# Scan loop of the first layer: TensorE sums the former unit's state ahead of the experts' products

## The chip, the core and the metric

The kernel runs as one program on one core of a Trainium2 chip. The metric is the device time of a run in microseconds. The core has five engines that run side by side and meet only at semaphores: TensorE (PE, with its weight loads shown apart as PEld), VectorE (DVE), ScalarE (ACT), GpSimd (POOL) and SyncE (SP, which here issues the DMAs). Each engine works off its own instructions in the order in which the program gives them.

## The reference, cut to what matters

The reference is four layers, each `x + attn(norm(x)) * silu(ffn(norm(x)))`, on 2 sequences of 1024 tokens with 128 channels. The change lies in layer 0, whose two halves are computed together:

```
# attention half: a selective scan, 256 channels, 16 states a channel
def step(h, inp):
    dt_s, B_s, C_s, x_s = inp
    dA = jnp.exp(dt_s[..., None] * A)
    h = h * dA + (dt_s * x_s)[..., None] * B_s[:, None, :]
    y = jnp.einsum('bds,bs->bd', h, C_s)
    return (h, y)

# feed-forward half: 8 experts of three 128x128 products each, on every token
h = relu(einsum('bsd,edo->ebso', x, w1) + b1)
h = relu(einsum('ebso,eop->ebsp', h, w2) + b2)
y = relu(einsum('ebso,eop->ebsp', h, w3) + b3)
v = einsum('ebso,bse->eo', y, w_tok)      # weighed by the router, summed over tokens
```

## The kernel before, in words

Channels lie on the 128 partitions, time along the free dimension. The scan is cut into 64 *units* `u`: a sequence, one of two blocks of 128 channels, and one of 16 states. A unit is one pass over 1024 time steps. The experts are cut into 32 *items* `q`: one expert on one block of 512 tokens. One item goes with two units. All of it is one loop over the units, written out on each engine; nothing but the order in the code and the semaphores sets what runs when.

In unit `u` the engines do this (the names in italics are used below):

- TensorE: *spread(u+1)* (L400, two bf16 products) puts the row of B of the next unit on all partitions, in PSUM. It waits for *drive(u)*, which reads the same PSUM banks. *sum(u-1)* (L409) adds the state of the unit before, times C, into a PSUM accumulator, by two fp32 products with the identity; in the trace each such product is two MATMUL records, so a sum is four. It waits for *state(u-1)*. And there are the experts' products: in an odd unit the second product of item `q = u//2`, *f2(q)* (L639); in an even unit the first product of item `q = u/2`, *f1(q)* (L644), and then the third of the item before, *f3(q-1)* (L648).
- VectorE: *drive(u)* (L582) multiplies by the spread row, then *scan(u)* (L585) runs the recurrence.
- ScalarE: *decay(u)* (L487), the exponential that scan(u) reads, into one pair of PSUM banks; it waits for scan(u-1), which reads the same banks. Behind it come the activations of the experts: in an odd unit *r1(q)* (L658) after f1(q) and *r3(q-1)* (L663) after f3(q-1); in an even unit *r2* (L669) after f2, and a sum over the weighed result (L672). Once in 16 units, *sum_out* (L482) takes the accumulator out.
- GpSimd: *state(u)* (L605) multiplies the scan's result by C. In an odd unit it first does *weigh* (L677), which multiplies r3's result by the router's weights:

```
for u in range(len(UNITS)):
    if u % 2 and u >= 3:
        f0_weigh_pool(pool, u // 2 - 1)
    pool.wait_ge(m0["scan"], u + 1)
    pool.wait_ge(c_in[u % 3], 16 * (u // 3 + 1))
    pool.tensor_tensor(HS[u % 4], HS[u % 4], CB[u % 3], ALU.mult).then_inc(m0["state"], 1)
...
def f0_weigh_pool(pool, q):
    pool.wait_ge(f0["r3"], q + 1)
```

So in an odd unit `u = 2q+1` GpSimd does weigh(q-1) before state(u), and weigh(q-1) waits for r3(q-1), which ScalarE does in the same unit, from f3(q-1), which TensorE did in unit `u-1`. SyncE loads the rows of C, up to three units ahead, and the router's weights.

Of the kernel before, what the change touches and what calls it, by code (L numbers as in the profile page):

```python
# [106 lines left out]
def build(nc, a, out, upto=4):  # L107

    ctx = ExitStack()
    with ctx:  # L110
# [72 lines left out]
        def blk(t, k):  # L183
            return t[:, k * BL:(k + 1) * BL]
# [43 lines left out]
        def norm_pe(pe, r, src, ready=None, ready_at=0, use=None):  # L228


            def var(k):
                pe.wait_ge(norm["square"], NB * r + k + 1)
                if k >= 2:
                    pe.wait_ge(norm["log"], NB * r + k - 1)
                pe.matmul(ps[:, 2 + k % 2, :], ones_d[:, :], sq[:, k % 2, :], start=True, stop=True).then_inc(norm["var"], 1)

            for k in range(NB):
                if ready is not None:
                    pe.wait_ge(ready, ready_at + k + 1)
                if k >= 2:  # L240
                    pe.wait_ge(norm["centred"], NB * r + k - 1)
                pe.matmul(ps[:, k % 2, :], ones_d[:, :], blk(src, k), start=True, stop=True).then_inc(norm["mean"], 1)
                if k >= 1:
                    var(k - 1)
                if use is not None and k >= 2:
                    pe.wait_ge(norm["out"], NB * r + k - 1)
                    use(k - 2)
            var(NB - 1)
            if use is not None:
                for k in (NB - 2, NB - 1):  # L250
                    pe.wait_ge(norm["out"], NB * r + k + 1)
                    use(k)
# [110 lines left out]
        def l0_pe(pe):  # L363
            pe.wait_ge(load["weights"], 16 * len(FIRST))
            norm_pe(pe, 2, X1, m0["dve"], m0["scaled"])
            pe.wait_ge(f0["rt_out"], 1)
            for k in range(NB):
                pe.wait_ge(norm["out"], NB * 2 + k + 1)
                for m in range(2 * MI):
                    n = 2 * MI * k + m  # L370
                    if n >= 4:
                        pe.wait_ge(m0["act"], m0["evac"] + n - 3)
                    pe.matmul(ps[:, 4 + m, :], W["in_proj"][:, m * P:(m + 1) * P], blk(H0, k),
                              start=True, stop=True).then_inc(m0["pe"], 1)
            for k in range(NB):
                b, h = divmod(k, NB // BATCH)
                pe.wait_ge(m0["act"], m0["xs"] + MI * (b + 1))
                if k >= 2:
                    pe.wait_ge(m0["act"], m0["xd_out"] + k - 1)
                    pe.wait_ge(m0["c_out"], k - 1)  # L380
                    pe.wait_ge(m0["dve"], m0["bc"] + k - 1)
                for part, (c0, c1) in enumerate(((0, DR), (DR, DR + 2 * DS))):
                    for m in range(MI):
                        mm = pe.matmul(ps[0:c1 - c0, 2 * (k % 2) + part, :],
                                       W["x_proj"][:, m * (DR + 2 * DS) + c0:m * (DR + 2 * DS) + c1],
                                       XS[:, MI * b + m, h * BL:(h + 1) * BL], start=(m == 0), stop=(m == MI - 1))
                    mm.then_inc(m0["pe"], 1)
            for k in range(NB):
                pe.wait_ge(m0["act"], m0["xd_out"] + k + 1)
                for m in range(MI):  # L390
                    n = MI * k + m
                    if n >= 4:
                        pe.wait_ge(m0["dve"], m0["delta"] + n - 3)
                    pe.matmul(ps[:, 4 + n % 4, :], W["dt_proj"][:, m * P:(m + 1) * P], blk(dt_low, k),
                              start=True, stop=True).then_inc(m0["pe"], 1)

            def spread(u):
                b, _, n = UNITS[u]
                for h in range(2):
                    mm = pe.matmul(ps[:, BMM + h, :], sel[:, n, :], parts[:, b * SEQ + h * BL:b * SEQ + (h + 1) * BL], start=True, stop=True)  # L400
                mm.then_inc(m0["b_mm"], 1)

            def add_up(u):
                b, m, n = UNITS[u]
                if n == 0 and u:
                    pe.wait_ge(m0["act"], m0["sum_out"] + MI * b + m)
                pe.wait_ge(m0["state"], u + 1)
                for h in range(2):
                    mm = pe.matmul(ps[:, YACC + h, :], ident[:, :], HS[u % 4][:, h * BL:(h + 1) * BL],  # L409
                                   start=(n == 0), stop=(n == DS - 1))  # L410
                mm.then_inc(m0["ysum"], 1)

            pe.wait_ge(m0["dve"], m0["bc"] + NB)
            pe.wait_ge(const["ready"], 3)
            spread(0)
            pe.wait_ge(load["pooled"], 16 * len(POOLED))
            for u in range(len(UNITS)):
                if u + 1 < len(UNITS):
                    pe.wait_ge(m0["drive"], u + 1)
                    spread(u + 1)  # L420
                f0_experts_pe(pe, u)
                if u >= 1:
                    add_up(u - 1)
            add_up(len(UNITS) - 1)
            f0_experts_pe(pe, len(UNITS))
            pe.wait_ge(f0["r3"], E * NB)
            for k in range(NB):
                b, h = divmod(k, NB // BATCH)
                pe.wait_ge(m0["dve"], m0["ygate"] + MI * (b + 1))
                for m in range(MI):  # L430
                    mm = pe.matmul(ps[:, k, :], W["out_proj"][:, m * P:(m + 1) * P],
                                   XS[:, MI * b + m, h * BL:(h + 1) * BL], start=(m == 0), stop=(m == MI - 1))
                mm.then_inc(m0["pe"], 1)
# [200 lines left out]
        def f0_experts_pe(pe, u):  # L634

            q, half = divmod(u, 2)
            if half:
                pe.wait_ge(f0["r1"], q + 1)
                pe.matmul(ps[:, EX, :], weight("f2", q), r1[q % 2], start=True, stop=True).then_inc(f0["h2"], 1)  # L639
                return  # L640
            if q >= 1:
                pe.wait_ge(f0["r2"], q)
            if q < E * NB:
                pe.matmul(ps[:, EX, :], weight("f1", q), blk(XN, q % NB), start=True, stop=True).then_inc(f0["h1"], 1)  # L644
            if q >= 1:
                if q >= 2:
                    pe.wait_ge(f0["r3"], q - 1)
                pe.matmul(ps[:, EY, :], weight("f3", q - 1), r2[(q - 1) % 2], start=True, stop=True).then_inc(f0["h3"], 1)  # L648
# [1205 lines left out]
        @block.tensor  # L1854
        def _(pe):
            pe.wait_ge(const["ready"], 1)
            pe.wait_ge(load["x"], 16 * NB)
            norm_pe(pe, 0, X)
            f0_pe(pe)
            l0_pe(pe)  # L1860
            f0_mix_pe(pe)
            if upto >= 2:
                l1_pe(pe)
            if upto >= 3:
                l2_pe(pe)
                f2_pe(pe)
            if upto >= 4:
                l3_pe(pe)
                f3_pe(pe)
# [106 lines left out]
```

## Time and profile before

| | us |
|---|---|
| three runs, median (lowest to highest) | 1351.88 (1346.26 to 1352.38) |
| the profiled execution's own time | 1346.07 |
| its span, first to last instruction | 1344.3 |
| first scan starts / last scan ends | 156.0 / 382.0 |
| busy in the span: PE, DVE, ACT, POOL | 1169.9, 972.0, 798.7, 549.8 |

The loop that the change touches fills some 226 us of the span, a sixth. The page's busy shares are means over all four layers, so they say little of it; the rows below are of the loop alone. A matmul's end is modelled: its record reaches a little into the next one's, so starts are the better measure of how fast TensorE goes on. "[0.44 <-ACT ssum L669]" behind a row is the time that the engine sat idle before it, and what ended that.

### The profile page before, as it was taken

The page shows a single profiled execution, that of the slowest core. Times are in us where ns is not written, and L with a number is a line of the kernel's source. Part 1 is how long each engine was busy: PE and PEld are TensorE (multiplying, and loading weights), DVE is VectorE, ACT ScalarE, POOL GpSimd, SP SyncE. Part 2 cuts the span into 40 slices and gives each one's busy share as a digit, 9 for nine tenths or more (in the row PEclk, how much of TensorE's full clock was granted, in tenths as well). Part 3 has the DMA queues.
Part 4 walks back from the last instruction along what each step waited for, and adds up shares of the span by engine and source line. Part 5 has one row for each costly group of instructions (what it writes and reads, how often), then busy time and mean ns, then how long its engine had stood idle before and what let it go on. Part 6 is the DMA issues. An engine that isn't in the chain of part 4 may idle for free.

```text
span 1344.3 us, 14496 instructions
## 1 busy us (share of the span) xinstructions
PE 1169.9 (87%) x4978; PEld 617.1 (46%) x4978; DVE 972.0 (72%) x1393; ACT 798.7 (59%) x1097; POOL 549.8 (41%) x291
## 2 busy tenths in 40 slices
PE   5677599999988798999658999999999999797888
PEld 1231144444433343444435666666566666432554
DVE  4557899999986435325668999999899999623353
ACT  4454666666645324222657888888888888534542
POOL 8000288888850655453002545445445454500000
PEclk8879599999998899999869999999999999998999
DMA  3000255555531211111000000000000000000000
GB/s 117 0 2 8 94 183 189 180 191 182 187 129 68 70 34 39 39 41 28 0 2 14 21 15 15 21 14 21 15 14 21 15 15 15 1 0 0 1 1 32
DMA packets 30825, 68.35 MB, mean 51 GB/s; under 512 B 6072, under 2 KB 11736, under 8 KB 30488
## 3 DMA queue, kind: packets, MB, share of 16 engines
q1 hardware_dynamic: 30752, 67.43, 15.4%
q8 instruction: 40, 0.66, 0.2%
q14 instruction: 33, 0.27, 0.1%
HBM read 65.18 MB, written 1.44 MB: 50 GB/s over the span
## 4 chain that ended last, share of the span: by engine, by line
DVE 38%; PE 38%; ACT 17%; issue 5%; POOL 1%; DMA 0%; DVEq 0%; POOLq 0%; SPq 0%; ACTq 0%
DVE work L585 10%; DVE work L1412 6%; DVE work L1431 5%; ACT ps L487 5%; PE ps L880 5%; PE ps L1066 4%; PE ps L896 3%; PE ps L888 3%; ACT work L1273 3%; DVE yd L1476 3%; ACT work L1268 3%; PE ps L1107 2%; DVE work L1479 2%; PE ps L1675 1%; PE ps L1575 1%
## 5 line engine op out<-in xcount | busy, mean ns | idle before, releaser
L1540 POOL TENSOR_TENSOR ssum<-ssum,rs 128x1024 f32<-128x1024 f32 x32 | 77.1, 2408 | 221.3 <-DVE work L1412 219.0
L585 DVE TENSOR_TENSOR_SCAN work<-ps,work 128x1024 f32<-128x1024 f32 x64 | 146.6, 2290 | 8.8
L605 POOL TENSOR_TENSOR work<-work 128x1024 f32<-128x1024 f32 x43 | 102.5, 2383 | 116.7 <-DVE work L585 116.7
L1412 DVE SCALAR_TENSOR_TENSOR work<-work,w_t 128x1024 f32<-128x1024 f32 x96 | 123.3, 1285 | 24.2 <-ACT work L1273 21.9
L870 POOL TENSOR_TENSOR work<-work,ssum 128x1024 f32<-128x1024 f32 x32 | 77.0, 2406 | 127.7 <-DVE work L955 79.3
L409 PE MATMUL ps<-work,ident 128*128 128x512 f32 x256 | 123.0, 604 | 2.5 <-POOL work L605 2.4
L955 DVE TENSOR_TENSOR work<-work,ps 128x512 f32<-128x512 f32 x64 | 43.9, 687 | 109.4 <-PE ps L888 109.2
L487 ACT ACTIVATE ps<-work,A 128x1024 f32<-128x1024 f32 x64 | 71.6, 1119 | 83.3 <-DVE work L585 81.8
L934 ACT ACTIVATE work<-ps 128x512 f32<-128x512 f32 x64 | 38.1, 597 | 131.2 <-PE ps L880 131.2
L1548 POOL TENSOR_TENSOR yd<-yd,work 128x896 f32<-128x896 f32 x32 | 67.1, 2096 | 69.7 <-DVE work L1479 69.7
L1455 DVE SCALAR_TENSOR_TENSOR work<-work,ps 128x64 f32<-128x64 f32 x384 | 79.3, 275 | 6.2
L409 PEld LDWEIGHTS ps<-work,ident 128*128 128x128 f32 x256 | 49.0, 193 | 66.6 <-issue 55.2
L1431 DVE TENSOR_TENSOR work<-ps,work 128x512 f32<-128x512 f32 x128 | 79.2, 680 | 0.0
L582 DVE TENSOR_TENSOR work<-work,ps 128x1024 f32<-128x1024 f32 x64 | 76.5, 1196 | 0.4 <-PE ps L400 0.3
L1551 POOL TENSOR_TENSOR work<-yd,work 128x1024 f32<-128x1024 f32 x32 | 75.5, 2359 | 2.5
L1464 DVE SCALAR_TENSOR_TENSOR work<-work 128x1024 f32<-128x1024 f32 x64 | 75.3, 1218 | 0.0
L1291 ACT ACTIVATE work<-ps 128x512 f32<-128x512 f32 x128 | 72.8, 596 | 1.8 <-PE ps L1083 1.5
L1072 PE MATMUL ps<-work,w_t 128*128 128x512 f32 x128 | 62.1, 609 | 9.5 <-ACT work L1268 9.5
L1130 PE MATMUL ps<-work,wo_t 128*128 128x512 f32 x128 | 64.9, 631 | 2.6 <-POOL work L1551 2.6
L880 PE MATMUL ps<-work 128*128 128x512 f32 x128 | 66.2, 643 | 1.1 <-ACT work L934 1.1
L1122 PEld LDWEIGHTS ps<-work 128*64 128x64 f32 x1024 | 55.3, 137 | 24.9 <-issue 24.9
L1107 PE MATMUL ps<-work 128*128 128x128 f32 x448 | 63.7, 282 | 2.9 <-DVE work L1431 0.5
(342 smaller groups left out, 2604.4 us busy)
## 6 DMA issues: line engine op xcount, KB each, us to landing
work<-bc_rows SPq DMA_DIRECT2D x43, 512.0 KB, 3.6
yd<-bc_rows SPq DMA_DIRECT2D x21, 512.0 KB, 3.7
rs<-w_rows SPq DMA_DIRECT2D x32, 256.0 KB, 3.4
ssum<-share_rows SPq DMA_DIRECT2D x32, 256.0 KB, 3.0
w_t<-in_tile_w SPq DMA_DIRECT2D x32, 195.5 KB, 2.4
work<-in_w SPq DMA_DIRECT2D x1, 2048.0 KB, 8.0
shared<-in_f SPq DMA_DIRECT2D x3, 512.0 KB, 5.8
work<-in_x SPq DMA_DIRECT2D x4, 256.0 KB, 3.5
```

The costliest lines, as they stand in the source:

```text
L409: mm = pe.matmul(ps[:, YACC + h, :], ident[:, :], HS[u % 4][:, h * BL:(h + 1) * BL], start=(n == 0), stop=(n == DS - 1))
L487: act.activation(pair(DABANK), in_halves(DL[:, MI * b + m, :]), ACT.Exp, scale=A[:, m * DS + n:m * DS + n + 1]).then_inc(m0["decay"], 1)
L582: dve.tensor_tensor(h, DX[:, MI * b + m, :], flat_pair(BMM), ALU.mult).then_inc(m0["drive"], 1)
L585: dve.tensor_tensor_scan(h, flat_pair(DABANK), h, 0.0, ALU.mult, ALU.add).then_inc(m0["scan"], 1)
L605: pool.tensor_tensor(HS[u % 4], HS[u % 4], CB[u % 3], ALU.mult).then_inc(m0["state"], 1)
L870: pool.tensor_tensor(hid[n % NH], hid[n % NH], share_bc[n % len(share_bc)].unsqueeze(1).to_broadcast([P, 2, BL]), ALU.mult).then_inc(f1["w ...
L880: pe.matmul(ps[:, GATE_BANK[m], :], W["w13"][:, c:c + P], blk(XN, k), start=True, stop=True).then_inc(f1["gate"], 1)
L1107: mm = pe.matmul(four(MID + k)[:, c % 4, :], BT[:, b * TB + c, :], HDD[:, c * P:(c + 1) * P], start=True, stop=True)
L1412: c = dve.scalar_tensor_tensor(HC[u], HP[:, tap:tap + SEQ], par(u, "taps", tap), HC[u], ALU.mult, ALU.add)
L1431: dve.tensor_tensor(heads(dst)[:, chunks], ps[:, FRONT + k, :].rearrange("p (c h q) -> p c h q", h=2, q=P2), bc3, ALU.mult).then_inc(done, 1)
L1455: part = dve.scalar_tensor_tensor(ST[:, c, cols], ST[:, c - 1, cols], CDEC[:, b * TB + c, 2 * t + h:2 * t + h + 1], four(MID + k)[:, c % 4 ...
L1540: pool.tensor_tensor(ssum[:, b, :], ssum[:, b, :], rs[:, :, :].rearrange("p k t -> p (k t)"), ALU.add).then_inc(m2["ss"], 1)
```

## The change

In the loop over the units, TensorE does sum(u-1) behind spread(u+1) and ahead of the experts' products of unit `u`; before, it did it behind them. Nothing is added or taken away, and the other engines' programs are the same.

```diff
                 if u + 1 < len(UNITS):
                     pe.wait_ge(m0["drive"], u + 1)
                     spread(u + 1)
-                f0_experts_pe(pe, u)
                 if u >= 1:
                     add_up(u - 1)
+                f0_experts_pe(pe, u)
             add_up(len(UNITS) - 1)
             f0_experts_pe(pe, len(UNITS))
             pe.wait_ge(f0["r3"], E * NB)
```

TensorE's program in units 2 and 3 before, with what each instruction waits for (m0_drive is raised by drive, m0_state by state, f0_r1 and f0_r2 by the experts' activations):

```order
L400 MATMUL ps<-parts,sel 128x512 [waits m0_drive]
L400 MATMUL ps<-parts,sel 128x512
L644 MATMUL ps<-work,shared 128x512 [waits f0_r2]
L648 MATMUL ps<-ssum,shared 128x512
L409 MATMUL ps<-work,ident 128x512 [waits m0_state]
L409 MATMUL ps<-work,ident 128x512
L400 MATMUL ps<-parts,sel 128x512 [waits m0_drive]
L400 MATMUL ps<-parts,sel 128x512
L639 MATMUL ps<-ssum,shared 128x512 [waits f0_r1]
L409 MATMUL ps<-work,ident 128x512 [waits m0_state]
L409 MATMUL ps<-work,ident 128x512
```

In an even unit f1 and f3 (L644, L648) stand between the spread and the sum, in an odd unit f2 (L639). The same two units now:

```order
L400 MATMUL ps<-parts,sel 128x512 [waits m0_drive]
L400 MATMUL ps<-parts,sel 128x512
L409 MATMUL ps<-work,ident 128x512 [waits m0_state]
L409 MATMUL ps<-work,ident 128x512
L644 MATMUL ps<-work,shared 128x512 [waits f0_r2]
L648 MATMUL ps<-ssum,shared 128x512
L400 MATMUL ps<-parts,sel 128x512 [waits m0_drive]
L400 MATMUL ps<-parts,sel 128x512
L409 MATMUL ps<-work,ident 128x512 [waits m0_state]
L409 MATMUL ps<-work,ident 128x512
L639 MATMUL ps<-ssum,shared 128x512 [waits f0_r1]
```

The pair of L409 that waits for m0_state moved from behind the experts' products to ahead of them, in both kinds of unit.

## Rows read from the trace of the kernel before

**Rows 1.** Windows, the loop at full clock: us, PE, PEld, DVE, ACT, POOL busy, clock, DMA.
```profile
164.00:384.00 220.00, 218.97 (x558) 92.09 (x557) 211.06 (x125) 145.71 (x219) 183.38 (x94) 1.00 0.52 180
```

**Rows 2.** Chain of waits, one unit of the loop: start us, us, what.
```profile
177.65 2.30 DVE work L585
179.97 1.13 ACT ps L487
```

**Rows 3.** Timeline, units 56 and 57: start us, us, engine, line, operation.
```profile
354.88 2.29 DVE L585 TENSOR_TENSOR_SCAN work<-ps,work 128x1024 f32<-128x1024 f32 x1
...
355.44 1.12 PE L644 MATMUL ps<-work,shared 128*128 128x512 f32 x2
...
356.40 1.02 PE L648 MATMUL ps<-ssum,shared 128*128 128x512 f32 x2
...
357.26 1.88 PE L409 MATMUL ps<-work,ident 128*128 128x512 f32 x4
...
358.83 0.68 ACT L663 ACTIVATE w_t<-ps,vec 128x512 f32<-128x512 f32 x1
358.97 0.60 PE L400 MATMUL ps<-parts,sel 96*128 96x512 bf16 x2
...
359.58 1.27 POOL L677 TENSOR_TENSOR w_t<-w_t,rs 128x512 f32<-128x512 f32 x1
...
360.27 1.88 PE L409 MATMUL ps<-work,ident 128*128 128x512 f32 x4
...
360.81 2.36 POOL L605 TENSOR_TENSOR work<-work 128x1024 f32<-128x1024 f32 x1
...
361.97 2.29 DVE L585 TENSOR_TENSOR_SCAN work<-ps,work 128x1024 f32<-128x1024 f32 x1
361.98 0.60 PE L400 MATMUL ps<-parts,sel 96*128 96x512 bf16 x2
```

**Rows 4.** Waits in the loop: who for whom, us in total, times, longest.
```profile
PEld ps L400 <- DVE work L582: 20.5, 49, 2.2
...
PEld ps L644 <- ACT ssum L669: 9.4, 23, 0.4
PEld ps L409 <- POOL work L605: 5.5, 21, 0.5
```

**Rows 5.** Timeline, GpSimd at the loop's start: state(1) and state(3).
```profile
161.88 2.36 POOL L605 TENSOR_TENSOR work<-work 128x1024 f32<-128x1024 f32 x1 [1.18 <-DVE work L585]
...
169.14 2.37 POOL L605 TENSOR_TENSOR work<-work 128x1024 f32<-128x1024 f32 x1
```

**Rows 6.** Timeline, the loop's end, from state(63) on.
```profile
381.41 0.69 ACT L669 ACTIVATE ssum<-ps,vec 128x512 f32<-128x512 f32 x1 [0.64 <-PE ps L639]
...
382.08 3.32 POOL L605 TENSOR_TENSOR work<-work 128x1024 f32<-128x1024 f32 x1
...
385.45 0.30 PEld L409 LDWEIGHTS ps<-work,ident 128*128 128x128 f32 x2 [3.19 <-POOL work L605]
...
388.46 1.53 PE L648 MATMUL ps<-ssum,shared 128*128 128x512 f32 x2
...
388.70 1.02 ACT L482 ACTIVATE work<-ps 128x1024 f32<-128x1024 f32 x1 [5.83 <-PE ps L409]
...
390.03 0.69 ACT L663 ACTIVATE w_t<-ps,vec 128x512 f32<-128x512 f32 x1 [0.30 <-PE ps L648]
...
390.79 1.72 POOL L677 TENSOR_TENSOR w_t<-w_t,rs 128x512 f32<-128x512 f32 x1 [5.39 <-ACT w_t L663]
...
391.31 2.29 DVE L588 SCALAR_TENSOR_TENSOR work<-work,vec 128x1024 f32<-128x1024 f32 x1
```

**Rows 7.** Windows of later stages, columns as in Rows 1.
```profile
500.00:520.00 20.00, 17.91 (x48) 8.22 (x47) 10.05 (x15) 8.06 (x11) 11.42 (x7) 1.00 0.13 44
1280.00:1300.00 20.00, 17.45 (x96) 11.73 (x96) 10.80 (x28) 8.55 (x21) 0.00 (x0) 1.00 0.01 1
```

**Rows 8.** Timeline of TensorE in those stages: one idle time of each.
```profile
510.50 1.16 PE L795 MATMUL ps<-wks,work 128*128 128x128 f32 x8 [2.09 <-DVE work L843]
...
1286.06 1.80 PE L1675 MATMUL ps<-work 128*128 128x128 f32 x14 [0.55 <-DVE work L1726]
```

## The prediction, made before the changed kernel ran

> **What bounds the kernel now.** I read the windows of the loop first, then the chain of waits, the timeline of one pair of units, the waits in total, and last the loop's two ends. Between 164 and 384 us TensorE shows 218.97 us busy of 220, at a clock of 1.00 [rows 1], which looks like the bound. The chain says otherwise: it runs scan, decay, scan, decay, with no TensorE in it [rows 2]. Scan(u) frees the PSUM banks, decay(u+1) fills them in 1.13 us, the next scan takes 2.30; with the hand-offs a unit is 3.54 us, and a pair, from the scan at 354.88 to the one at 361.97, is 7.09 [rows 3]. A modelled end reaches into the next matmul, so I take TensorE's own work from starts [rows 3]: f1 0.86 (0.96 less 0.10, see below), f3 356.40 to 357.26 0.86, a sum 357.26 to 358.97 1.71, spread and f2 together 358.97 to 360.27 1.30, the second sum 360.27 to 361.98 1.71, the other spread 0.44. That is 6.88 us of 7.09: not the bound, but 0.21 us from it. That it comes back early is seen in its waits for drive, 49 times and 20.5 us, and for r2, 23 times and 9.4 us [rows 4]. For state it waits 5.5 us in all [rows 4]: the experts' products fill the time in which GpSimd makes the state.
>
> **The change, step by step.** No instruction is added, removed or resized, on any queue. What moves is one wait: sum(u-1), with its wait for state(u-1), stands ahead of f1, f3 or f2, so these now wait too, and everything that waits for them.
>
> First the wait itself. State(57) starts at 360.81 and takes 2.36, so it is there at 363.17; TensorE starts the spread of unit 58 at 361.98 and needs 0.44 for it, to 362.42 [rows 3]. Sum(57), now next, would stand 0.75 us. Against that the wait for r2 goes, since r2 will be there by the end of a sum of 1.71: 0.10 us a pair of the matmuls' time (the 9.4 us are idle time of the weight loads, which mostly lies beside a running matmul). Were this all, TensorE's 6.88 plus 0.75 would be 7.63 a pair.
>
> But the wait feeds itself. Who waits for f3? ScalarE's r3; GpSimd's weigh waits for r3; and state of the odd unit is queued behind weigh on GpSimd. So there is now a ring with two units a turn: state(57) lets sum(57) go, then f1 and f3 of unit 58, then r3 and weigh of unit 59, then state(59). Before, sum(57) stood behind f3 of its unit, and the ring closed only over four units. A turn of the ring, each term from starts where engines go on without a break, from ends where another engine waits:
>
> - GpSimd's state to TensorE's weight load: 385.45 less 385.40 (382.08 + 3.32), 0.05 [rows 6]
> - a weight load that can't be done ahead, since it waits too: f1 after its wait shows 1.12 us and f3 without one 1.02, so 0.10 [rows 3]
> - the sum 1.71, f1 0.86, f3 to its end 1.02 [rows 3]
> - TensorE to ScalarE: 390.03 less 389.99 (388.46 + 1.53), 0.04 [rows 6]
> - r3 0.68 [rows 3]; ScalarE to an idle GpSimd, 390.79 less 390.72 (390.03 + 0.69), 0.07 [rows 6]
> - weigh to the start of state behind it, 359.58 to 360.81, 1.23; state 2.36 [rows 3]
>
> The sum is 8.12 us, against 7.09 for scan and decay, 6.88 for TensorE and about 5.95 (2.36 twice and 1.23) for GpSimd. The longest ring sets the pace: a pair becomes 8.12 us, 1.03 more.
>
> How many turns: from state(1), which starts at 161.88, to state(63), at 382.08, are 31 turns; before they took 220.2 us, 7.10 each [rows 5, 6]. Now 31 times 8.12 is 251.7, so **+31.5 us**. Three smaller terms. At the first turn TensorE is still warming up; its 1.71, 0.86 and 0.86 would cost up to 3.4 more at half the clock, of which the first turn before shows only 0.16 (161.88 to 169.14 is 7.26 [rows 5]); I take +1. In units 17, 33 and 49 sum(u-1) also waits for sum_out, which is queued behind r3: r3, sum_out 1.02 [rows 6], sum, f2 and a spread come to some 0.25 us more than the ring's way by weigh and state, three times: +0.8. At the loop's end sum_out is over at 389.72, but VectorE only reaches the last block at 391.31 [rows 6]; VectorE's earlier blocks start from scan(63), which in the new order is done a good while before state(63), so up to 1.6 us of the delay is given back: -1. In all **+32 us**.
>
> The other edits in this move cost nothing that I can find: the spread keeps its place behind drive, and is late for drive(u+1) only where the ring already has delayed the unit; the buffers of states come free with the sums, which are now earlier in their unit; the loads of C are issued from state and have the same distance to it.
>
> The profiled execution took 1346.07 us, of which 1344.3 are span; 32 more is 1378. It is the fast end of the three runs shown (1346.26, 1351.88, 1352.38). The stretch behind the loop starts later but is not changed. As I can't know which of the two levels the next runs take, I go from the middle, 1349, and predict **1381 us**.
>
> **The rivals.**
>
> *No change: the delay is absorbed.* GpSimd idles 1.14 us a pair (7.09 less 5.95), more than the 0.75 that sum(57) waits, and a delay that came once would vanish there. For that, f3 would have to get past the waiting sum. At the loop's end f3(31) was ready when r2 was, at 382.10 (381.41 + 0.69), while the sum before it stood until 385.45; f3 started at 388.46, behind the sum [rows 6]. So matmuls don't overtake, and the delay comes in each turn. It would give 1346 to 1352. Chance 0.07.
>
> *Faster: TensorE is the bound after all.* It is busy 99.5% of the window [rows 1], and the 9.4 us for r2 [rows 4] go, as a sum stands in front. Were all of these on the path, the loop would be 9.4 us shorter: 1336.7. It decides at the point where state(u-1) is there when the spread ends; in unit 58 it is 0.75 us late even by the times of before, and the chain has no TensorE [rows 2, 3]. Chance 0.03.
>
> *Much slower: the clock falls.* TensorE goes from no idle time to 1.2 us in each 8.12 (8.12 less 6.88), 85% busy. At 1.2 GHz its 6.88 become 13.8 a pair. If it were there half of the time, a pair would be about 10.9, +118 us, 1464. Against it: two later stages at 18 and 17.5 busy of 20 us show a granted clock of 1.00, that is 2.4 GHz [rows 7], with a gap of 2.09 us in one and gaps like 0.55 again and again in the other [rows 8]. Chance 0.05. A rule speaks for this rival: the Trainium skill, in "TensorE: Matmul & The Clock Gate", section "A second HAM failure mode: psum-queue depth-cycling", tells of a kernel in which TensorE "micro-idles between MM groups frequently enough that HAM oscillates", that is, short stops that come again and again suffice to switch the clock back and forth. By that the pace would be this rival's; the two stages agree with the short stops, not with the fall, so I keep it small.
>
> **How the numbers follow.** The forecast has 0.85. Its own bounds: if the hand-offs, the drain of f3 (1.02 less 0.86) and the exposed weight load overlap where I add them, a turn is 7.70, +19 us, with the last small term 1364 from the lower base. If every pair pays the 0.25 of the units with sum_out, a turn is 8.37, +39, and with the warm-up up to 3 from the upper base 1394. So the range is 1364 to 1394; it holds nearly all of the forecast's 0.85 and leaves the three rivals out. About 0.5%, 6.8 us, is what a measurement of this kernel can tell from no change, since its three runs are spread by 6.1 us. Slower has the forecast and the clock: 0.90. Same has the first rival, 0.07; faster 0.03.
>
> **What would show it.** Right: a scan-to-scan distance of two units of 8.1 us; TensorE idle about 1.1 us before the sums of odd units, released by GpSimd; GpSimd idle about 2.2 us (8.12 less 5.95) before each weigh, released by r3; the clock at 1.00; the last scan's end near 414 in place of 382; in the chain, GpSimd and TensorE in the place of scan and decay. Wrong: weigh still starting right behind the state before it, or pairs of 7.1 us (first rival), pairs below 7.09 (second), a clock below 0.9 within the loop (third), or pairs near 7.6: the wait without the ring.

## The result, and the profile after

The changed kernel takes 1380.87 us (median of four runs, 1380.70 to 1386.10) beside 1350.85 for the kernel before (1346.26 to 1352.38). The ratio is 1.0237, 95% interval 1.0202 to 1.0273: slower, by 27 to 37 us.

The profiled execution after took 1386.1 us, span 1384.4. From the first scan's start to the last one's it is 255.5 us (157.8 to 413.3), where it was 223.7 (156.0 to 379.7): +31.8 us within the loop. The two profiled executions are 40 us apart. Of the other 8 about 1 lies in the loop's end and the rest in code that wasn't touched; the last section comes back to that.

The window of the loop after (us, then PE, PEld, DVE, ACT, POOL busy with counts, granted clock, DMA share and GB/s), beside [rows 1]:

```profile
164.00:416.00 252.00, 221.39 (x556) 91.99 (x555) 214.25 (x125) 147.25 (x217) 181.68 (x92) 1.00 0.46 159
```

TensorE was busy 218.97 of 220 us and now is 221.39 of 252, 88%. DVE fell from 96 to 85%, POOL from 83 to 72%: no engine is full any more. The clock stayed at 1.00.

The timeline of one pair of units after, all engines, only the instructions of the ring and the scans (answers to [rows 3]):

```profile
377.33 2.35 POOL L605 TENSOR_TENSOR work<-work,yd 128x1024 f32<-128x1024 f32 x1
...
379.73 1.98 PE L409 MATMUL ps<-work,ident 128*128 128x512 f32 x4 [0.99 <-POOL work L605]
...
380.75 2.29 DVE L585 TENSOR_TENSOR_SCAN work<-ps,work 128x1024 f32<-128x1024 f32 x1 [0.22 <-ACT ps L487]
...
381.55 1.02 PE L644 MATMUL ps<-work,shared 128*128 128x512 f32 x2
...
382.40 1.02 PE L648 MATMUL ps<-ssum,shared 128*128 128x512 f32 x2
...
383.46 0.69 ACT L663 ACTIVATE w_t<-ps,vec 128x512 f32<-128x512 f32 x1 [0.17 <-PE ps L648]
...
384.23 1.27 POOL L677 TENSOR_TENSOR w_t<-w_t,rs 128x512 f32<-128x512 f32 x1 [2.24 <-ACT w_t L663]
...
385.46 2.35 POOL L605 TENSOR_TENSOR work<-work 128x1024 f32<-128x1024 f32 x1
...
387.86 1.99 PE L409 MATMUL ps<-work,ident 128*128 128x512 f32 x4 [0.99 <-POOL work L605]
...
388.88 2.29 DVE L585 TENSOR_TENSOR_SCAN work<-ps,work 128x1024 f32<-128x1024 f32 x1 [0.22 <-ACT ps L487]
```

Read it as a ring. State of an odd unit ends at 379.68; the sum starts 0.05 later; f1 at 381.55, f3 at 382.40, ending at 383.42; r3 0.04 later; r3 ends at 384.15, weigh starts at 384.23; the next odd unit's state starts at 385.46 and ends at 387.81; 0.05 later the next sum. From sum to sum and from scan to scan it is 8.13 us. Wherever the ring goes over to another engine, that engine had stood idle, and the bracket names the step before as what ended it; f1, f3 and state follow on their own engine without a break. That is what a closed ring of waits looks like.

The waits in total over the loop after (who for whom, us, times, longest), beside [rows 4]:

```profile
POOL w_t L677 <- ACT w_t L663: 67.4, 31, 2.2
ACT ssum L658 <- PE ps L644: 55.8, 31, 2.0
...
PEld ps L409 <- POOL work L605: 41.4, 28, 1.5
...
PE ps L409 <- POOL work L605: 27.1, 28, 1.0
DVE work L582 <- PE ps L400: 22.5, 28, 0.9
```

The weight loads of the sum waited 5.5 us for state before and wait 41.4 now; the waits of f1 for r2, 9.4 us before, are gone from the list. New in it is GpSimd, which waits 67.4 us for r3. Scan and decay now wait at several places for work that the ring holds back; these waits follow from it and don't set the pace.

The chain of waits after, one turn (start us, us, what), beside [rows 2]:

```profile
381.99 2.20 issue
...
384.23 0.08 POOL w_t L677
384.31 1.15 issue
385.46 2.15 POOL work L605
387.61 0.15 issue
387.77 2.36 POOL work L605
```

Scan and decay are gone from it. It runs along GpSimd, with "issue" where GpSimd waits or its work isn't put down to one instruction; this view did not follow the ring over to TensorE and ScalarE. The brackets of the timeline did.

GpSimd at both ends of the loop, timeline after, state(1), state(3) with state(4) in one row, and state(63), beside [rows 5, 6]:

```profile
163.70 2.35 POOL L605 TENSOR_TENSOR work<-work 128x1024 f32<-128x1024 f32 x1 [1.18 <-DVE work L585]
...
173.03 4.66 POOL L605 TENSOR_TENSOR work<-work 128x1024 f32<-128x1024 f32 x2
...
418.01 3.33 POOL L605 TENSOR_TENSOR work<-work 128x1024 f32<-128x1024 f32 x1
```

State(1) to state(63) is 254.3 us where it was 220.2.

### The profile page after: what moved, and what is told of

It reads as the page before. It is cut to its first block, busy times and chain, and to the rows that moved or that the text cites. A ratio compares the mean times of both kernels' runs of the same rounds, so it can differ in the third digit from the quotient of the medians.

```text
span 1384.4 us, 14496 instructions
## 1 busy us (share of the span) xinstructions
PE 1177.5 (85%) x4978; PEld 620.0 (45%) x4978; DVE 975.8 (70%) x1393; ACT 801.7 (58%) x1097; POOL 549.5 (40%) x291
## 4 chain that ended last, share of the span: by engine, by line
PE 37%; DVE 25%; issue 13%; POOL 12%; ACT 12%; DMA 1%; POOLq 0%; DVEq 0%; SPq 0%; ACTq 0%
POOL work L605 11%; DVE work L1412 6%; DVE work L1431 5%; PE ps L880 4%; PE ps L1066 4%; PE ps L896 3%; PE ps L888 3%; ACT work L1273 3%; DVE yd L1476 3%; ACT work L1268 3%; PE ps L1107 2%; DVE work L1479 2%; PE ps L235 2%; PE ps L1675 1%; PE ps L1575 1%
## 5 line engine op out<-in xcount | busy, mean ns | idle before, releaser
L585 DVE TENSOR_TENSOR_SCAN work<-ps,work 128x1024 f32<-128x1024 f32 x64 | 146.6, 2291 | 15.4 <-ACT ps L487 10.7
L409 PE MATMUL ps<-work,ident 128*128 128x512 f32 x256 | 126.6, 617 | 33.7 <-POOL work L605 30.0
L409 PEld LDWEIGHTS ps<-work,ident 128*128 128x128 f32 x256 | 46.5, 192 | 86.9 <-POOL work L605 45.0
L677 POOL TENSOR_TENSOR w_t<-w_t,rs 128x512 f32<-128x512 f32 x32 | 41.2, 1289 | 72.8 <-ACT w_t L663 72.8
```

The source lines that it names most:

```text
L585: dve.tensor_tensor_scan(h, flat_pair(DABANK), h, 0.0, ALU.mult, ALU.add).then_inc(m0["scan"], 1)
```

## The experiments

Two theories went into them. The ring: one wait of TensorE closes a ring over GpSimd and ScalarE, and the longest ring sets the pace. The rival: each moved sum costs a stall of its own on TensorE, and such stalls add. All were timed against the kernel before in the same rounds. "Pair" is the distance of two scans two units apart, in the steady part of the loop.

| | pair: expected by the ring, measured | first to last scan | ratio to before (95%) |
|---|---|---|---|
| before | 7.09 | 223.7 | |
| changed | 8.12, 8.13 | 255.5 | 1.0237 (1.0202 to 1.0273) |
| e1: only even units | 8.1, 8.14 | 254.6 | 1.0269 (1.0242 to 1.0296) |
| e2: only odd units | 7.47, 7.49 | 239.3 | 1.0115 (1.0096 to 1.0133) |
| e3: sum of two units ago | 7.09, 7.09 | 228.0 | 1.0066 (1.0050 to 1.0082) |
| e4: half a weigh | 7.5, 7.59 | 241.8 | 1.0123 (1.0102 to 1.0145) |
| e5: f1, sum, f3 | 7.27, 7.28 | 230.5 | 1.0071 (1.0057 to 1.0085) |
| e6: f3, sum, f1 | 7.86, 7.87 | 246.9 | 1.0191 (1.0168 to 1.0214) |
| e7: e6, r3 first | 7.48, 7.49 | 234.9 | 1.0098 (1.0084 to 1.0111) |

No interval contains 1: every variant is slower than before, e2 to e5 and e7 by less than 2%. The totals lie above what was expected of them in every run, by 1.6 to 4.2 us: by the medians e1 to e7 are 35.2, 15.4, 8.8, 17.0, 10.5, 25.6 and 13.7 us over before, where 31, 12, at most 5, 14, at most 7, 24 and 12 stood. The argument rests on the pairs; a total also holds the loop's two ends and the code around it.

**e1, the change in even units only.**

```diff
+                if u % 2:
+                    f0_experts_pe(pe, u)
                 if u >= 1:
                     add_up(u - 1)
-                f0_experts_pe(pe, u)
+                if u % 2 == 0:
+                    f0_experts_pe(pe, u)
```

> Half of the change: the sum stands ahead of the experts' products in even units only (ahead of f1 and f3), in odd units behind f2 as before. Ring theory: the ring of state, sum, f1, f3, r3 and weigh lies wholly in what moved in the even units, so all of the loss stays: a pair of units at 8.1 us, about 31 us over the kernel before. Rival, each moved sum costs its own stall, and the odd units have their share: a pair near 7.6 us, about 16 us over before.

The scans of two even units (timeline):

```profile
371.82 2.29 DVE L588 TENSOR_TENSOR_SCAN work<-ps,work 128x1024 f32<-128x1024 f32 x1
...
379.96 2.29 DVE L588 TENSOR_TENSOR_SCAN work<-ps,work 128x1024 f32<-128x1024 f32 x1
```

A pair is 8.14 us: this half alone makes the whole loss, as the ring says. The rival's 7.6 is out.

**e2, the change in odd units only.** As e1, with `u % 2` and `u % 2 == 0` exchanged.

> The other half: the sum stands ahead of f2 in odd units only, in even units behind f1 and f3 as before. Ring theory: the ring through GpSimd is open again, and the 8.1 us a pair are gone; but f2 now ends right before the next unit's spread and f1, which waits for r2 of it, so a smaller ring on TensorE and ScalarE should show: f2 1.02, hand-off 0.03, r2 0.69, 0.05 and 0.10 for the wait, f1 0.86, f3 0.86, two sums of 1.71, a spread 0.44, in all 7.47 a pair, about 12 us over before, with TensorE waiting for r2 and not for state. Rival, shares that add: what the even half leaves of the whole loss, about 1 us if that half shows 31, 16 if it shows 16. Rival, no cost at all in odd units: 7.09 a pair, the time of before.

TensorE and ScalarE around f2 (L642 here), r2 (L672) and f1 (L647), timeline:

```profile
372.81 1.12 PE L647 MATMUL ps<-work,shared 128*128 128x512 f32 x2 [0.34 <-ACT ssum L672]
...
378.50 1.02 PE L642 MATMUL ps<-ssum,shared 128*128 128x512 f32 x2
...
379.56 0.69 ACT L672 ACTIVATE ssum<-ps,vec 128x512 f32<-128x512 f32 x1 [1.64 <-PE ps L642]
...
380.30 1.13 PE L647 MATMUL ps<-work,shared 128*128 128x512 f32 x2 [0.34 <-ACT ssum L672]
```

From f1 to f1 it is 7.49 us. The bracket shows what it waits for: not state but r2, of an f2 that stands only a spread ahead of it. So the odd half has a price too, by a ring of its own, and the halves don't add: the two ratios come to +36 and +16 us on 1348.5, together 52, and the whole change costs 32. With both halves in place only the longer ring is felt. The rival of shares that add, about 1 us here after e1 had shown the whole loss, is out, and so is no cost at all. From first to last scan e2 is 15.6 us over before, of which its longer pairs make some 12.6; most of the rest is at the three places where the accumulator is taken out, with two steps of 4.2 us each in place of 3.7. The expectation had left those out.

**e3, the changed order, but the sum of two units ago.**

```diff
-                if u >= 1:
-                    add_up(u - 1)
+                if u >= 2:
+                    add_up(u - 2)
                 f0_experts_pe(pe, u)
+            add_up(len(UNITS) - 2)
             add_up(len(UNITS) - 1)
```

> The changed order, but the sum is of two units ago (u-2 in place of u-1), so that its state is there long before. Nothing else moves; the four state buffers and all products stay as they are. Ring theory: the wait goes, the ring opens, scan and decay are the bound again: 7.09 a pair and the time of before within 5 us. Rival, the place of the products behind the sum costs by itself (f3 later in its unit, whatever the wait): a pair stays above 7.5 us and the loss above 12 us.

The pairs are 7.09 us: the order itself costs nothing, the wait does. The time is another matter: 8.8 us over before by the medians, where at most 5 were expected. 4.3 us of them are in the loop: four steps from scan to scan are 1.1 to 1.2 us longer than the rest, one at the start (where before had lost 0.4, too) and three where the accumulator is taken out. The first of the three (timeline; L483 is sum_out, L488 decay, L586 the scan):

```profile
219.95 1.88 PE L409 MATMUL ps<-work,ident 128*128 128x512 f32 x4
...
221.87 1.02 ACT L483 ACTIVATE work<-ps 128x1024 f32<-128x1024 f32 x1 [1.47 <-PE ps L409]
...
222.79 1.11 ACT L488 ACTIVATE ps<-work,A 128x1024 f32<-128x1024 f32 x1
...
224.00 2.29 DVE L586 TENSOR_TENSOR_SCAN work<-ps,work 128x1024 f32<-128x1024 f32 x1 [1.33 <-ACT ps L488]
```

Sum(15) now comes a unit later, sum_out waits 1.47 us for it, and the next decay is queued behind sum_out. The expectation had left that out. The other 4 to 5 us are not in the loop's rows. Between the profiled executions, which are 8.9 us apart, 1.9 of them lie ahead of the first scan and 1.7 right behind the loop: there the last eight products of the layer's output (L432) take 5.40 us, where before they took 3.70, and the granted clock is 0.63 from 401 to 404 us, where before it was 1.00 from 395 to 398.6. What made these two differ stays open.

**e4, the changed kernel with half a weigh.**

```diff
-            pool.tensor_tensor(r3, r3, wbc[q % 2], ALU.mult).then_inc(f0["pooled"], 1)
+            pool.tensor_tensor(r3[:, 0:BL // 2], r3[:, 0:BL // 2], wbc[q % 2][:, 0:BL // 2], ALU.mult).then_inc(f0["pooled"], 1)
```

> The changed kernel, where GpSimd's weigh multiplies only 256 of the 512 columns; the other half of the experts' results stays unweighed. Ring theory: weigh is a term of the ring, so its half, an estimate of 0.6 us from the 1.23 of the full one, comes off every turn: 7.5 a pair, about 18 us faster than the changed kernel, 14 slower than before. Rival, TensorE's stall before the sum is the price and GpSimd, idle 2.2 us a pair, is no bound: no change, 8.1 a pair and 32 over before.

The line of weigh (ns min, median, max), and two scans of the timeline:

```profile
L677 POOL TENSOR_TENSOR w_t<-w_t,rs x32: 727/733/1631, 173.6 to 412.1; 128x256 f32<-128x256 f32 x32
```

```profile
374.60 2.29 DVE L585 TENSOR_TENSOR_SCAN work<-ps,work 128x1024 f32<-128x1024 f32 x1
...
382.19 2.29 DVE L585 TENSOR_TENSOR_SCAN work<-ps,work 128x1024 f32<-128x1024 f32 x1
```

Half the columns take 0.73 us, not 0.6 less than 1.27 as estimated but 0.54, and the pair falls from 8.13 to 7.59, by the same 0.54. An instruction on an engine that is idle for more than 2 us of each pair gives back all of what it is shortened by. The rival, by which GpSimd can't matter, is out.

**e5, f1 ahead of the sum and f3 behind it, and e6, the other way round.** In both the odd units are as before. The third argument of `f0_experts_pe` says which of f1 and f3 it does; that part of the edit is not shown.

```diff
+                # e5: "1" and "3"; e6: "3" and "1"
+                if u % 2:
+                    f0_experts_pe(pe, u)
+                else:
+                    f0_experts_pe(pe, u, "1")
                 if u >= 1:
                     add_up(u - 1)
-                f0_experts_pe(pe, u)
+                if u % 2 == 0:
+                    f0_experts_pe(pe, u, "3")
```

> In even units the sum stands between f1 and f3: spread, f1, sum, f3. In odd units it is behind f2, as before. Ring theory: the ring goes through sum and f3 alone, without f1: 0.05, 0.10, sum 1.71, f3 1.02, 0.04, r3 0.69, 0.07, weigh 1.23, state 2.36, in all 7.27 a pair, 0.18 over scan and decay; 4 to 7 us over before, since the loop first uses up its slack. Rival, f3 behind a sum that waits for state is enough for the loss: 8.1 a pair and 30 us over.

> In even units f3 stands ahead of the sum and f1 behind it: spread, f3, sum, f1. In odd units the sum is behind f2, as before. Ring theory: f3 no longer waits for the sum, but r3 still does, since ScalarE does r1 ahead of it and r1 waits for f1: 0.05, 0.10, sum 1.71, f1 1.02, 0.04, r1 0.59 to the start of r3, r3 0.69, 0.07, weigh 1.23, state 2.36, in all 7.86 a pair, about 24 us over before. Rival, only TensorE's order of sum and f3 makes the ring: it is open, 7.09 a pair and the time of before.

Two scans of e5 (timeline):

```profile
376.16 2.29 DVE L590 TENSOR_TENSOR_SCAN work<-ps,work 128x1024 f32<-128x1024 f32 x1
...
383.44 2.29 DVE L590 TENSOR_TENSOR_SCAN work<-ps,work 128x1024 f32<-128x1024 f32 x1
```

7.28 us: the ring without f1, where the rival had 8.1. By time it is 10.5 us over before, more than the 4 to 7 expected; from first to last scan it is 6.8. Another 2.2 are in the loop's end, where the first addition of the layer's output starts 17.4 us after the last scan's start and not 15.2 as before; only the last 1.5 us are outside.

One turn of e6 (timeline; L649 is f1, L663 r1, L668 r3, L682 weigh, L590 the scan):

```profile
382.25 2.29 DVE L590 TENSOR_TENSOR_SCAN work<-ps,work 128x1024 f32<-128x1024 f32 x1 [0.72 <-ACT ps L492]
...
386.68 1.02 PE L649 MATMUL ps<-work,shared 128*128 128x512 f32 x2
...
387.74 0.69 ACT L663 ACTIVATE ssum<-ps,vec 128x512 f32<-128x512 f32 x1 [2.04 <-PE ps L649]
...
388.33 0.68 ACT L668 ACTIVATE w_t<-ps,vec 128x512 f32<-128x512 f32 x1
...
389.09 1.27 POOL L682 TENSOR_TENSOR w_t<-w_t,rs 128x512 f32<-128x512 f32 x1 [1.96 <-ACT w_t L668]
...
390.12 2.29 DVE L590 TENSOR_TENSOR_SCAN work<-ps,work 128x1024 f32<-128x1024 f32 x1 [0.72 <-ACT ps L492]
```

7.87 us. Here f3 is ahead of the sum and had long been done, yet weigh still waits 1.96 us for r3 (2.24 in the changed kernel), since r3 is queued on ScalarE behind r1, and r1 waits for f1. A ring closes through a queue as well as through data.

**e7, as e6, with r3 ahead of r1 on ScalarE.**

```diff
             if half:
-                if q < E * NB:
-                    ...  # r1(q)
                 if q >= 1:
                     ...  # r3(q-1)
+                if q < E * NB:
+                    ...  # r1(q)
                 return
```

> As e6_f3_sum_f1, and ScalarE does r3 ahead of r1 in odd units. Ring theory: the ring through GpSimd is open, so the 7.86 a pair go; what is left is f1 behind the sum, whose r1 the f2 of the next unit waits for behind one spread: f1 1.02, 0.04, r1 0.69, 0.05 and 0.10, f2 0.86, sum 1.71, spread 0.44, f3 0.86, sum 1.71, in all 7.48 a pair, about 12 us over before, with TensorE's waits on r1 and GpSimd's weigh without a long wait. Rival, the ring through ScalarE's order was not it: 7.86 a pair as in e6_f3_sum_f1.

Two scans, and f2 (L644) behind r1 (L668 here), timeline:

```profile
372.64 2.29 DVE L590 TENSOR_TENSOR_SCAN work<-ps,work 128x1024 f32<-128x1024 f32 x1
...
380.13 2.29 DVE L590 TENSOR_TENSOR_SCAN work<-ps,work 128x1024 f32<-128x1024 f32 x1
```

```profile
378.33 0.69 ACT L668 ACTIVATE ssum<-ps,vec 128x512 f32<-128x512 f32 x1 [1.64 <-PE ps L649]
...
379.07 0.30 PEld L644 LDWEIGHTS ps<-ssum,shared 128*128 128x128 f32 x2 [0.84 <-ACT ssum L668]
379.07 1.12 PE L644 MATMUL ps<-ssum,shared 128*128 128x512 f32 x2 [0.34 <-ACT ssum L668]
```

With no change on TensorE against e6, the exchange of two activations takes a pair from 7.87 to 7.49 us and the kernel from 1372 to 1360. What is left is the next ring, f1 to r1 to f2. So the step through ScalarE's order was the one that held e6.

None of these orders comes below the kernel before, whose pair is that of scan and decay.

## Why the prediction was right

The bound of before: scan and decay, with TensorE near but not on the path. The chain shows it, and e3, with TensorE's wait gone and the rest of the new order in place, is back at 7.09 us a pair. No run made scan or decay shorter, so it is not shown that a pair would then be shorter too.

The ring: its turn was forecast at 8.12 us and is 8.13 in the steady part. Its terms, read from the rows above: hand-off 0.05, sum with the exposed load 1.82, f1 0.85, f3 1.02, hand-off 0.04, r3 0.69, hand-off 0.08, weigh to state 1.23, state 2.35; none is off by more than 0.01. e1 places it in the even units, e4 shows that GpSimd's weigh is a term of it at full weight, e5 takes f1 out of it and finds 0.85 us less, and e6 and e7 show the term on ScalarE.

The smaller terms: the first turn, forecast at +1, is 9.33 us (163.70 to 173.03), 1.2 over a regular one. The size is right, the way to it is not: the prediction put it at the ring's own products at half the clock, and these ran at full clock, 1.71 us from sum(1) to f1 and 0.86 from f1 to f3. It is sum(0) that ran at a granted clock of 0.50, from 162.57 until f2 followed at 166.10; with f2 and a spread behind it, sum(1) started at 167.40, 1.35 us after the end of state(1) and not 0.05, which is the 1.2 once the 0.10 of an exposed weight load is taken off (timeline after):

```profile
162.57 3.69 PE L409 MATMUL ps<-work,ident 128*128 128x512 f32 x4 [0.30 <-POOL work L605]
...
167.40 1.88 PE L409 MATMUL ps<-work,ident 128*128 128x512 f32 x4
```

From state(1) to state(63) the loop grew by 34.1 us; 31 turns of 8.13 less 7.10 are 31.9, the first turn adds 1.2, so about 1.0 is left for the three units with sum_out, where 0.8 was forecast. The loop's end: VectorE's first addition of the layer's output (L595) starts 34.7 us later than before, 32.9 of that since the first scan, so it gave back 1.2 of the 34.1, where 1 was forecast. Its row before and its row after:

```profile
394.87 1.28 DVE L595 TENSOR_TENSOR work<-ps,work 128x512 f32<-128x512 f32 x2
```

```profile
429.55 0.67 DVE L595 TENSOR_TENSOR work<-ps,work 128x512 f32<-128x512 f32 x1
```

The sum, +32, against +32.9 in the profile for loop and end together, and 1.0237 times 1350, +32, by the ratio. That the median came out at 1380.87 by a forecast of 1381 has some luck in it: the middle of two levels of before was a guess, and the twenty runs of before lie between 1345.37 and 1352.38 us with no gap of 2 us among them: they don't show two levels.

The rivals. The delay was not absorbed: GpSimd's idle time went into the wait before weigh. TensorE was not the bound of before: in e3 its weight loads wait for r2 only 1.0 us in all (L645 is f1, L670 r2), and the pair is no shorter:

```profile
PEld ps L645 <- ACT ssum L670: 1.0, 3, 0.3
```

The clock did not fall: 1.00 over the window with stops of 0.99 us in each 8.13, so the two stages of [rows 7, 8] were the better guide here. The prediction missed one thing without harm: the odd half has a ring of 7.49 us, hidden below the longer one; its text held that nothing else in the move cost anything. Two of its signs came out in part: TensorE's stop before the sum of an odd unit is 0.99 us, where about 1.1 stood, and the chain names GpSimd but not TensorE.

## What to carry to other kernels

When a wait is moved ahead of other work in one engine's queue, follow that work through the other engines until it comes back to what the wait is for. If it does, add the durations and hand-offs around the ring and divide by the rounds of the loop that it spans: the longest such ring is the pace, and idle time on its engines does not shorten it. Rings don't add up, so undoing half of such a change may give back nothing (e1) or about half (e2), and the queue order of an engine off the path can be a link like any data. A cheap cure is to wait for something older, as e3 does; what is queued behind the older result, such as sum_out, should then move with it, which no run here tried.

## What the runs showed of the hardware that had not been expected

Pairs inside the loop came out within 0.1 us of sums of rows in every kernel, but code that none of the kernels touches differs by some us between the nine profiled executions: the first scan starts at 154.7 to 159.2 us, and what follows the last scan's start, whose first 15 to 18 us alone belong to the loop's end, takes 964.6 (before) to 971.1 us (changed). The kernel before has the least of the nine, and only one profile, so whether the edits have a share in this stays open. The last few us of a total can't be put down to the edit by one profile.

One place of it is seen between the two profiles, in the stage some 250 us behind the loop, which starts 35.6 us later after the change. Window and one line of products, before (columns as in the first window above, and as in the timelines):

```profile
650.00:660.00 10.00, 9.52 (x46) 6.41 (x46) 5.98 (x19) 4.45 (x8) 1.80 (x1) 0.83 0.00 0
```

```profile
655.47 8.81 PE L1191 MATMUL ps<-work,shared 128*128 128x512 f32 x16
```

and after, the window moved by the 35.6 us:

```profile
685.60:695.60 10.00, 9.82 (x43) 7.70 (x43) 4.26 (x14) 3.69 (x6) 1.80 (x1) 0.63 0.00 0
```

```profile
692.66 10.02 PE L1191 MATMUL ps<-work,shared 128*128 128x512 f32 x16
```

The granted clock is 0.83 in the one and 0.63 in the other, and the same 16 matmuls take 8.81 and 10.02 us; they start 37.2 us later than before, where the stage began 35.6 later. In this stage TensorE stops and starts for small products (32 and 8 columns), and the stretch at 1.2 GHz falls on other matmuls in the two executions: the eight small products (L1172) next ahead of the sixteen took 1.08 us before and 1.91 after. Some 3 us of the 8 between the two profiles arise here, as the next stage's first matmul (L1066) starts 38.7 us later.

The other profiles speak against a cost of the edit. From its first small product (L1172) to L1066 this stage takes 36.3 us before and 39.4 after. But it takes 39.4 in e4 as well, whose loop is 13.8 us shorter than the changed kernel's, and 34.5 in e2 and e5, less than before; over the nine it is 34.5 to 40.4. Its length does not follow the loop's. What decides where the slow stretch falls stays open.
